# Deformable sampling with one ramp per column instead of a two-step hat, and a new order at the head of the stage

## The chip, the cores and the metric

The program runs on one core of a Trainium2 chip. The metric is the device time of one execution in microseconds; for the kernel before it is the median of three runs. The engines are named as in the profile: PE (TensorE, matmul), PEld (its weight loads), DVE (VectorE), ACT (ScalarE), POOL (GpSimd), SP (SyncE, which here only issues DMAs).

## The reference, cut to what matters

The network has four blocks on an image batch of 8 x 32 x 16 x 16. Only the mixing part of the third block, `_L2_conv_ref`, is touched. It applies `_dcnv4` (a deformable 3 x 3 sampling) twice:

```python
def _dcnv4(t, H, W, Wv, bv, Wom, bom, Wo):
    value = (t @ Wv + bv).reshape(N, H, W, G, Cg)
    om = (t @ Wom + bom).reshape(N, H, W, G, 3 * K)
    offset = om[..., :2 * K].reshape(N, H, W, G, K, 2)
    mask = om[..., 2 * K:]
    ...
    loc_y = ys + ky + offset[..., 1]
    loc_x = xs + kx + offset[..., 0]
    sampled = _bilinear_gather(value, loc_y, loc_x)
    out = (sampled * mask[..., None]).sum(axis=4)
    return out.reshape(N, L, C) @ Wo
```

`_bilinear_gather` weighs the four pixels around a location by `(1 - wy) * (1 - wx)` and so on, and pixels outside the image count as zero. In one dimension that is a sum over all pixels p of `max(0, 1 - |loc - p|) * v[p]`. After the first pass stand a batch normalization and a ReLU, after the second a normalization, the shortcut and a 1 x 1 convolution.

## The kernel before

All five engines have their own hand-written instruction streams; semaphores join them, and no planner or tool changes the order. The stage runs twice (`turn` 0 and 1, called the first and second pass here), each pass over eight images. The text counts images from 1; `b` in the code, steps and spreads count from 0. `K9` = 9 points in `G` = 4 groups make `KG` = 36 locations for a pixel.

**Head of a pass.** PE multiplies the normalized image with the offset weights (L1524). Image 1 lands in bank 4, images 2 to 4 in banks 0 and 1, each on top of the constant `base` (pixel coordinates plus bias), which `based` has put there with three matmuls (L1471, L1473) ahead of time: for the first pass before the normalization, for the second pass at the end of the first. Images 5 to 8 follow into banks 0 and 1 once these have been read, and DVE adds `base` to them (`offsets`, L973). DVE makes the columns `LXA` and rows `LY` of the locations: in `first_points` from the banks, in `points` from SBUF (L984 to L988). A column list has two entries, for the two halves of the image's rows; the one that doesn't apply is pushed far away. ACT copies the masks to `MM` (L622, L629) and spreads the image for the values to `XW` (L619); PE multiplies it to the values of images 1 to 4 in bank 2 (L1533), and DVE adds their bias into `VB` (`values`, L993).

**Column weights.** For each image PE transposes the columns (`turn_points`, L1488), ACT copies them to `LXT` (L579), PE spreads a third of them over 128 lanes into banks 4, 5 and 6 (`spread`, L1497), and ACT forms the hat in two steps (`hats`): `|x - p|` from the banks (L609), then `relu(1 - .)` in SBUF (L612). The next spread waits for the first of the two.

**Row weights.** `HY` holds the weights for nine rows. For images 1 to 4 POOL subtracts the row numbers (`rows_off`, L360) and ACT takes Abs (L597) and `relu(1 - .)` (L601); for images 5 to 8 ACT takes each row by itself (`rows_apart`, L586), at the places in the table `ROWS_AFTER`, and then L601. POOL multiplies by the mask (`masked`, L369).

**Products.** 48 steps in a pass, six to an image. A step is 6 matmuls of PE (`products`, L1514) into two banks, alternately 0, 1 and 2, 3; DVE multiplies them by the row weights (`sample`, L1010, 128 x 864). POOL adds the three thirds (`pairs`, `last`, L377, L386), and DVE reduces the image before in up to five pieces between the samples (`sums`, L1022, L1029, L1037). The values of images 5 to 8 are made in two pieces in the loop (`values_at`, 20 and 16 matmuls). After the last image come the output matmul, the batch statistics and the next pass.

PE runs the loop in the order of `spread_at`, `points_at` and `values_at`, which give the step behind which a spread, a transposition or a piece of values stands.

## Time and profile before

| what | us |
|---|---|
| median of 3 runs (414.03 to 414.76) | 414.09 |
| the profiled execution, its own time | 414.42 |
| its span, first to last instruction | 412.6 |
| busy: PE | 378.3 |
| busy: DVE | 332.2 |
| busy: ACT | 289.0 |
| busy: POOL | 166.4 |

The granted TensorE clock is 0.996 of full speed over the span. The two passes stand at about 143 to 231 us and 231 to 319 us of the span. The times below are starts and durations in that one execution. The busy shares of an engine are averages over stages with different limits, so the stage is read by its order in time.

### The profile page before, as it was taken

To read this page: it belongs to the slowest core of one execution; us is meant where nothing else is said; L and a number is where in the kernel's file an instruction comes from. 1 tells how busy PE (TensorE), PEld (TensorE's weight loads), DVE (VectorE), ACT (ScalarE), POOL (GpSimd) and SP (SyncE) were. 2 spreads that over 40 slices of the span, in tenths; PEclk is the share of its full clock that TensorE was granted. 3 is DMA by queue.
4 is the path that set the end of the run, shared out by engine and by line. 5 is a ranking of instruction groups with operands and counts; after the bars stand their busy time and mean duration, and the time that the engine had idled before them with its cause. 6 is when DMAs were issued, how large, how long until landed. Compare 5 with 4: busy or idle time off the path is not lost.

```text
span 412.6 us, 9850 instructions
## 1 busy us (share of the span) xinstructions
PE 378.3 (92%) x3996; PEld 259.4 (63%) x3996; DVE 332.2 (81%) x658; ACT 289.0 (70%) x514; POOL 166.4 (40%) x142
## 2 busy tenths in 40 slices
PE   6889999899899998899999998999999999999897
PEld 6676932223247756666677665667678786666575
DVE  3799697998973487999999587999996786999451
ACT  3865396998936579997760599977822627999471
POOL 5004100000000069899997378999994050001000
PEclk9999999999999999999999999999999899999999
DMA  7300040000015000000000000000000000000000
GB/s 302 140 3 0 2 98 2 2 0 2 2 37 243 2 2 2 2 2 3 2 2 0 2 2 2 2 2 2 2 2 1 2 2 1 2 2 1 2 2 27
DMA packets 1629, 9.29 MB, mean 23 GB/s; under 512 B 208, under 2 KB 976, under 8 KB 1104
## 3 DMA queue, kind: packets, MB, share of 16 engines
q1 hardware_dynamic: 1440, 8.59, 5.8%
q8 instruction: 32, 0.52, 0.5%
q14 instruction: 13, 0.11, 0.1%
q10 hardware_dynamic: 144, 0.07, 0.1%
HBM read 7.40 MB, written 0.26 MB: 19 GB/s over the span
## 4 chain that ended last, share of the span: by engine, by line
DVE 35%; PE 30%; ACT 14%; POOL 11%; issue 8%; DMA 1%; DVEq 0%; SPq 0%; ACTq 0%
PE bank L1434 6%; PE bank L1153 4%; POOL PRD L377 4%; DVE wb L1010 3%; PE bank L1514 3%; DVE PRD L1010 3%; ACT RINGS L679 3%; ACT RINGS L609 2%; DVE RINGS L908 2%; ACT RINGS L612 2%; DVE RINGS L899 2%; POOL RINGS L407 2%; POOL wb L377 2%; PE bank L1423 2%; PE bank L1497 2%
## 5 line engine op out<-in xcount | busy, mean ns | idle before, releaser
L1514 PE MATMUL bank<-VB,RINGS 64*128 64x144 f32 x1152 | 93.1, 298 | 6.2 <-DVE PRD L1010 3.1
L1514 PEld LDWEIGHTS bank<-VB,RINGS 64*128 64x128 f32 x1152 | 75.6, 186 | 28.1 <-issue 9.8
L1153 PE MATMUL bank<-cst 128*128 128x128 f32 x424 | 61.7, 289 | 0.0
L1153 PEld LDWEIGHTS bank<-cst 128*128 128x128 f32 x424 | 55.2, 200 | 5.5 <-issue 3.0
L360 POOL TENSOR_TENSOR HY<-OM,cst 128x324 f32<-128x324 f32 x16 | 11.6, 749 | 116.5 <-DVE LXA L955 112.6
L1010 DVE TENSOR_TENSOR wb<-bank,HY 128x864 f32<-128x864 f32 x48 | 50.4, 1050 | 5.0 <-PE bank L1514 4.8
L609 ACT ACTIVATE RINGS<-bank,cst 128x768 f32<-128x768 f32 x48 | 42.4, 884 | 15.2 <-PE bank L1497 15.1
L1010 DVE TENSOR_TENSOR PRD<-bank,HY 128x864 f32<-128x864 f32 x48 | 50.1, 1050 | 3.7 <-PE bank L1514 3.7
L612 ACT ACTIVATE RINGS<-RINGS,cst 128x768 f32<-128x768 f32 x48 | 45.0, 937 | 1.6
L550 ACT ACTIVATE RINGS<-PRD,wb 128x2048 f32<-128x2048 f32 (+1 forms) x21 | 39.4, 1918 | 4.5 <-PE bank L1434 3.5
L1434 PE MATMUL bank<-RINGS,cst 128*32 128x512 f32 x336 | 39.7, 594 | 2.4 <-DVE RINGS L908 2.0
L1497 PE MATMUL bank<-RINGS,cst 32*128 32x256 f32 x288 | 34.0, 425 | 4.1 <-ACT RINGS L609 3.9
L377 POOL TENSOR_TENSOR wb<-wb 128x864 f32<-128x864 f32 x16 | 32.3, 2027 | 4.3 <-DVE wb L1010 4.3
L377 POOL TENSOR_TENSOR PRD<-PRD 128x864 f32<-128x864 f32 x16 | 32.5, 2031 | 3.2 <-DVE PRD L1010 3.2
L679 ACT ACTIVATE RINGS<-RINGS,nm 128x256 f32<-128x256 f32 x64 | 31.6, 499 | 1.4 <-DVE nm L1108 1.3
L1434 PEld LDWEIGHTS bank<-RINGS,cst 128*32 128x32 f32 x336 | 10.3, 110 | 28.6 <-issue 18.2
L449 ACT ACTIVATE SQ<-XN 128x256 f32<-128x256 f32 x16 | 6.1, 417 | 30.7 <-DVE XN L744 28.6
L386 POOL TENSOR_TENSOR PRD<-PRD 128x432 f32<-128x432 f32 (+1 forms) x16 | 24.7, 1566 | 0.0
L1108 DVE CUSTOM_DVE_ANT_0 RINGS<-bank,wd 128x256 f32<-128x256 f32 x64 | 23.1, 419 | 1.4 <-PE bank L1641 1.4
L369 POOL TENSOR_TENSOR HY<-HY,OM 128x324 f32<-128x324 f32 x32 | 23.6, 760 | 0.9 <-ACT HY L601 0.9
L386 POOL TENSOR_TENSOR wb<-wb 128x432 f32<-128x432 f32 (+1 forms) x16 | 22.9, 1452 | 0.0
L1434 PE MATMUL bank<-wd,cst 128*32 128x512 f32 x168 | 20.8, 594 | 1.5 <-DVE wd L908 1.5
(280 smaller groups left out, 692.6 us busy)
## 6 DMA issues: line engine op xcount, KB each, us to landing
wd<-in_wd SPq DMA_DIRECT2D x1, 2793.0 KB, 9.5
wb<-in_wb SPq DMA_DIRECT2D x1, 2112.0 KB, 9.8
wc<-in_wc SPq DMA_DIRECT2D x1, 1027.0 KB, 11.8
cst<-in_cst SPq DMA_DIRECT2D x1, 766.0 KB, 5.1
PRD<-PRD SPq DMA_DIRECT2D x1, 324.0 KB, 3.6
PRD<-PRD SPq DMA_DIRECT2D x1, 323.9 KB, 4.7
PRD<-PRD SPq DMA_DIRECT2D x1, 323.8 KB, 4.7
XC<-in_x SPq DMA_DIRECT2D x2, 128.0 KB, 2.4
```

The costliest lines, as they stand in the source:

```text
L369: ins = pool.tensor_tensor(hy, hy, by_point(MM, 2 * b + half), ALU.mult)
L377: pool.tensor_tensor(second, second, first, ALU.add).then_inc(paired, 1)
L386: pool.tensor_tensor(second, second, third, ALU.add).then_inc(paired, 1)
L550: return act.activation(out, x, ACT.Abs, scale=-1.0, bias=view(wb, WB["lw"] + 9 * g + tap, [[1, 1]]))
L609: act.activation(view(HX, hx, [[NPIX, 3], [1, NPIX]]), view(bank[4], 0, [[512, 3], [1, NPIX]]), ACT.Abs, bias=cv("mx", 1)).then_inc(abs_do ...
L612: act.activation(view(HX, hx, [[1, 3 * NPIX]]), view(HX, hx, [[1, 3 * NPIX]]), ACT.Relu, scale=-1.0, bias=cv("one", 1)).then_inc(hat_ready, 1)
L679: ins = act.activation(view(SM3, at, [[1, 256]]), view(SM3, at, [[1, 256]]), ACT.Exp, scale=-1.0, bias=nm[:, u:u + 1], accum_out=rs[:, u:u ...
L1010: dve.tensor_tensor(view(prd(i, half), t * TRIO, [[3 * COLS, GP], [6 * NR, CG], [1, 6 * NR]]), view(bank[q % 2 * 2], 0, [[512, GP], [6 * N ...
L1153: pe.matmul(bk[:, 0:P], ident, ident, start=True, stop=True)
L1434: ins = pe.matmul(bank[2][32 * j:32 * j + 32, :], cv(rep, 32, 28 - 4 * g), two_images(slot, j), start=(n == 0), stop=(n == len(PE_JOBS) - ...
L1497: pe.matmul(bank[4 + quad][:, 0:NPIX], cv("select", P, t * P, 32 * quad, 32), view(LXT, i % 2 * NPIX, [[1, NPIX]], 32 * quad, 32), start=T ...
L1514: ins = pe.matmul(view(bank[q % 2 * 2 + gp], k3 * NR, [[3 * NR, 2 * CG], [1, NR]]), view(HX, b % 2 * HXN + (3 * t + k3) * NPIX + half * P, ...
```

## The change

- The values are multiplied from second differences of the image along a row instead of the image itself. ACT copies the image into `XP`, which has two zero columns at the left; POOL subtracts twice (`second_differences`: `XD`, then `XW`). The weight of a column is then one ramp `relu(loc + 1 - p)`, one ACT instruction straight from the banks (L648), and the `Abs` and the semaphore `abs_done` are gone. A location right of the image is taken care of by the mask: ACT forms `relu(16 - loc)` (`right_edge`, in place of the mask copies), DVE takes the smaller of that and 1 and multiplies by the mask (`modulation`). The bias of the values, `BV`, is put on two columns only.
- All four groups of locations (image 1; 2 to 4; 5 to 8 in two halves) are now read by DVE from PSUM. The late groups get banks 3 and 7, and PE puts `base` there by a matmul (`based_late`, L1520): bank 3 in `based`, bank 7 in the head of the pass. `offsets`, with its additions, and `points` from SBUF are gone.
- The values of images 1 to 4 are one block behind `turn_points(0)`, with the ninth row in bank 5. The first spread waits for DVE to have read them; the second stands behind the first product, the two filling matmuls behind it, and the second product waits for `modulation` of the third group. `turn_points(1)` moves from behind step 0 to behind step 2.
- Rows of images 3 and 4 go from POOL (`rows_off`) and Abs over to ACT's `rows_apart` in the table `PAIR_ROWS_AFTER`; that of images 5 to 8 starts later and has seven entries.
- The late values are made in four blocks of 8, 12, 8 and 8 matmuls instead of 20 and 16.

On ACT, at the head of the first pass and in image 1 (`OM` holds locations and masks, a `RINGS` output that reads `bank` is `LXT` or the column weights), before:

```order
L619 ACTIVATE RINGS<-XNC 128x288 x2
L622 ACTIVATE OM<-bank 128x72
L579 ACTIVATE RINGS<-bank 96x256
L629 ACTIVATE OM<-bank 128x2x3x36
L597 ACTIVATE HY<-HY 128x648
L601 ACTIVATE HY<-HY,cst 128x648
L609 ACTIVATE RINGS<-bank,cst 128x768
L612 ACTIVATE RINGS<-RINGS,cst 128x768
L609 ACTIVATE RINGS<-bank,cst 128x768
L612 ACTIVATE RINGS<-RINGS,cst 128x768
```

and after:

```order
L656 ACTIVATE RINGS<-XNC 128x16x16 x2
L614 ACTIVATE OM<-bank,cst 128x72
L607 ACTIVATE RINGS<-bank,cst 96x256
L633 ACTIVATE HY<-HY 128x648
L614 ACTIVATE OM<-bank,cst 128x2x3x36
L640 ACTIVATE HY<-HY,cst 128x648
L648 ACTIVATE RINGS<-bank,cst 128x768
L614 ACTIVATE OM<-bank,cst 128x4x36
L648 ACTIVATE RINGS<-bank,cst 128x768
L614 ACTIVATE OM<-bank,cst 128x4x36
L622 ACTIVATE HY<-OM,cst 128x4x3x12 x2
L648 ACTIVATE RINGS<-bank,cst 128x768
```

The second instruction of each third is gone, the copies of masks became the four `right_edge` instructions, and two rows of images 3 and 4 stand ahead of the last third.

On PE, from the second group of offsets to the second product of image 1, before:

```order
L1524 MATMUL bank<-wc,XNC 128x324 x2
L1533 MATMUL bank<-wc,RINGS 32x64 x16
L1488 MATMUL bank<-cst,LXA 96x128 x2
L1533 MATMUL bank<-wc,RINGS 32x64 x20
L1497 MATMUL bank<-RINGS,cst 128x256 x3
L1524 MATMUL bank<-wc,XNC 128x432 x2
L1153 MATMUL bank<-cst 128x128 x2
L1497 MATMUL bank<-RINGS,cst 128x256 x3
L1514 MATMUL bank<-VB,RINGS 128x16x9 x6
L1488 MATMUL bank<-cst,LXA 96x128 x2
```

and after:

```order
L1578 MATMUL bank<-wc,XNC 128x324 x2
L1520 MATMUL bank<-base,cst 128x432
L1537 MATMUL bank<-cst,LXA 96x128 x2
L1587 MATMUL bank<-wc,RINGS 32x64 x36
L1578 MATMUL bank<-wc,XNC 128x432
L1549 MATMUL bank<-RINGS,cst 128x256 x3
L1578 MATMUL bank<-wc,XNC 128x432
L1568 MATMUL bank<-VB,RINGS 128x16x9 x6
L1549 MATMUL bank<-RINGS,cst 128x256 x3
L1194 MATMUL bank<-cst 128x128 x2
L1568 MATMUL bank<-VB,RINGS 128x16x9 x6
```

One matmul of `base` stands ahead of the transposition, the values are in one block, and the second spread and the filling matmuls moved from ahead of the first product to behind it.

On PE, from the statistics of the first pass to the offsets of the second, before:

```order
L1153 MATMUL bank<-cst 128x128 x6
L1598 MATMUL bank<-c,cst 128x1 x2
L1471 MATMUL bank<-base,cst 128x216
L1473 MATMUL bank<-base,cst 128x324 x2
L1524 MATMUL bank<-wc,YC 128x108 x2
L1524 MATMUL bank<-wc,YC 128x324 x2
```

and after:

```order
L1194 MATMUL bank<-cst 128x128 x6
L1651 MATMUL bank<-c,cst 128x1 x2
L1512 MATMUL bank<-base,cst 128x216
L1514 MATMUL bank<-base,cst 128x324 x2
L1520 MATMUL bank<-base,cst 128x432
L1578 MATMUL bank<-wc,YC 128x108 x2
L1578 MATMUL bank<-wc,YC 128x324 x2
```

One matmul of 432 columns stands between `base` and the offsets.

The diff, cut to its core:

```diff
-ROWS_AFTER = {(0, 1): (0, 1), (1, 1): (1, 2), (1, 2): (2, 3), (2, 0): (3, 4), (2, 1): (4, 5), (2, 2): (5, 6), (3, 0): (6, 7),
-              (3, 1): (7, 8), (3, 2): (8, 9)}
+PAIR_ROWS_AFTER = {(0, 1): (0, 2), (0, 2): (2, 5), (1, 0): (5, 7), (1, 1): (7, 9)}
+ROWS_AFTER = {(1, 2): (0, 2), (2, 0): (2, 3), (2, 1): (3, 4), (2, 2): (4, 5), (3, 0): (5, 6), (3, 1): (6, 7), (3, 2): (7, 9)}
...
+        POINTS = ((0, 1, 0, 2, bank[4], 3 * KG), (1, B4 - 1, 0, 2, bank[0], 512), (B4, B4, 0, 1, bank[3], 0), (B4, B4, 1, 1, bank[7], 0))
...
+            def second_differences(turn, bh):
+                n = NBH * turn + bh + 1
+                xp, xd = bh * HH * XPW, bh * HH * (XPW - 1)
+                pool.wait_ge(xp_ready, n)
+                shifted = lambda s: view(XP, xp + s, [[XPW, HH], [1, XPW - 1]])
+                pool.tensor_tensor(view(XD, xd, [[XPW - 1, HH], [1, XPW - 1]]), shifted(1), shifted(0), ALU.subtract).then_inc(xd_ready, 1)
+                pool.wait_ge(xd_ready, n)
+                after(pool, val_done, VALUE_PIECES * turn)
+                shifted = lambda s: view(XD, xd + s, [[XPW - 1, NR], [7 * (XPW - 1), NA], [1, WW]])
+                pool.tensor_tensor(view(XW, bh * NR * NA * WW, [[NA * WW, NR], [WW, NA], [1, WW]]), shifted(1), shifted(0),
+                                   ALU.subtract).then_inc(xw_ready, 1)
...
             for turn in range(2):
+                second_differences(turn, 0)
                 rows_off(turn, 0)
                 rows_off(turn, 1)
                 masked(turn, 0)
-                rows_off(turn, 2)
-                rows_off(turn, 3)
+                second_differences(turn, 1)
...
-                act.activation(view(LXT, i % 2 * NPIX, [[1, NPIX]], n=LXW), bank[7][0:LXW, 0:NPIX],
-                               ACT.Copy).then_inc(lxt_ready, 1)
+                act.activation(view(LXT, i % 2 * NPIX, [[1, NPIX]], n=LXW), bank[7 if i % B else 6][0:LXW, 0:NPIX], ACT.Relu,
+                               scale=-1.0, bias=cst[0:LXW, CST["last"]:CST["last"] + 1]).then_inc(lxt_ready, 1)
...
+            def right_edge(turn, group):
+                b, count, first, halves, bk, half_step = POINTS[group]
+                act.wait_ge(lxa_ready, grouped(turn, group))
+                act.activation(view(LX, (2 * b + first) * KG, [[KG, halves], [2 * KG, count], [1, KG]]),
+                               view(bk, 0, [[half_step, halves], [3 * KG, count], [1, KG]]), ACT.Relu, scale=-1.0,
+                               bias=cv("past", 1)).then_inc(edge_ready, 1)
...
-                act.activation(view(HX, hx, [[NPIX, 3], [1, NPIX]]), view(bank[4], 0, [[512, 3], [1, NPIX]]), ACT.Abs,
-                               bias=cv("mx", 1)).then_inc(abs_done, 1)
-                act.wait_ge(abs_done, 3 * i + t + 1)
-                act.activation(view(HX, hx, [[1, 3 * NPIX]]), view(HX, hx, [[1, 3 * NPIX]]), ACT.Relu, scale=-1.0,
-                               bias=cv("one", 1)).then_inc(hat_ready, 1)
+                act.activation(view(HX, hx, [[NPIX, 3], [1, NPIX]]), view(bank[4], 0, [[512, 3], [1, NPIX]]), ACT.Relu, scale=-1.0,
+                               bias=cv("mx", 1)).then_inc(hat_ready, 1)
...
+            def modulation(turn, group):
+                b, count, first, halves, bk, half_step = POINTS[group]
+                dve.wait_ge(edge_ready, grouped(turn, group))
+                for half in range(halves):
+                    at = (2 * b + first + half) * KG
+                    ins = dve.scalar_tensor_tensor(view(MM, at, [[2 * KG, count], [1, KG]]), view(LX, at, [[2 * KG, count], [1, KG]]), 1.0,
+                                                   view(bk, half * half_step + 2 * KG, [[3 * KG, count], [1, KG]]), ALU.min, ALU.mult)
+                ins.then_inc(mm_ready, 1)
...
-                first_points(turn, bank[4], 3 * KG, 0, 1)
-                first_points(turn, bank[0], 512, 1, B4 - 1)
+                points(turn, 0)
+                points(turn, 1)
+                modulation(turn, 0)
                 values(turn)
-                offsets(turn, 0)
-                offsets(turn, 1)
-                points(B4, B4)
+                modulation(turn, 1)
+                points(turn, 2)
+                points(turn, 3)
+                modulation(turn, 2)
                 for b in range(B):
                     i = B * turn + b
                     for u in range(IMQ):
                         sample(i, *divmod(u, 2))
+                        if b == 0 and u == 0:
+                            modulation(turn, 3)
...
+                based_late(bank[3], 0)
...
+                if b == 1:
+                    pe.wait_ge(mm_ready, grouped(turn, 3))
...
-                after(pe, abs_done, 3 * i + t)
+                after(pe, hat_ready, 3 * i + t)
+                if k == 0:
+                    pe.wait_ge(mm_ready, grouped(turn, 0))
+                    pe.wait_ge(val_used, VALUE_PIECES * turn + 1)
...
                 if n == 0:
-                    pe.wait_ge(om_used, 2 * turn + 2)
-                    pe.wait_ge(val_used, VALUE_PIECES * turn + 1)
+                    pe.wait_ge(mm_ready, grouped(turn, 1))
+                if n == 1:
+                    keep_warm(bank[2], FILL_HATS)
+                    pe.wait_ge(mm_ready, grouped(turn, 2))
...
-                spread_at = {1: 2, 3: 3, 5: 4, 6: 5}
+                spread_at = {0: 1, 1: 2, 3: 3, 5: 4, 6: 5}
                 spread_at.update({2 * k - 5: k for k in range(6, 3 * B)})
-                values_at = {2 * IMQ + 1: 0, 3 * IMQ + 1: 1}
-                points_at = {0: 1}
+                values_at = {2 * IMQ: (0, 0, 2), 2 * IMQ + 1: (0, 2, 5), 3 * IMQ: (1, 5, 7), 3 * IMQ + 1: (1, 7, NR)}
+                points_at = {2: 1}
```

## Rows read from the trace of the kernel before

**Rows 1.** The page's costliest groups: line, tiles, count | busy us, mean ns | idle before

```profile
L609 ACT ACTIVATE RINGS<-bank,cst 128x768 f32<-128x768 f32 x48 | 42.4, 884 | 15.2 <-PE bank L1497 15.1
...
L612 ACT ACTIVATE RINGS<-RINGS,cst 128x768 f32<-128x768 f32 x48 | 45.0, 937 | 1.6
```

**Rows 2.** Stretches of the first pass: length; busy us of PE, PEld, DVE, ACT, POOL; clock, DMA

```profile
152.70:180.00 27.30, 24.60 (x322) 18.15 (x320) 23.46 (x30) 26.61 (x38) 24.37 (x20) 1.00 0.01 2
180.00:222.65 42.65, 40.03 (x477) 30.20 (x478) 42.23 (x57) 27.87 (x35) 41.73 (x29) 1.00 0.01 2
```

**Rows 3.** Timeline of DVE, first pass: start, us, line, operation [idle before <- releaser]

```profile
146.15 0.44 DVE L963 SCALAR_TENSOR_TENSOR OM<-AM,bank 128x108 f32<-128x108 f32 x2
...
147.40 0.75 DVE L993 TENSOR_TENSOR VB<-bank,wc 128x576 f32<-128x576 f32 x1
...
152.70 2.02 DVE L1010 TENSOR_TENSOR PRD<-bank,HY 128x864 f32<-128x864 f32 x2
...
160.53 1.06 DVE L1010 TENSOR_TENSOR wb<-bank,HY 128x864 f32<-128x864 f32 x1 [0.69 <-PE bank L1514]
...
164.83 1.06 DVE L1010 TENSOR_TENSOR wb<-bank,HY 128x864 f32<-128x864 f32 x1 [1.04 <-PE bank L1514]
...
171.04 1.06 DVE L1010 TENSOR_TENSOR PRD<-bank,HY 128x864 f32<-128x864 f32 x1 [0.74 <-PE bank L1514]
...
183.60 1.06 DVE L1010 TENSOR_TENSOR wb<-bank,HY 128x864 f32<-128x864 f32 x1 [0.42 <-PE bank L1514]
...
189.32 1.05 DVE L1010 TENSOR_TENSOR PRD<-bank,HY 128x864 f32<-128x864 f32 x1
...
222.65 2.13 DVE L1037 TENSOR_REDUCE SMT<-wb 128x8 f32<-128x432 f32 x4
```

**Rows 4.** Timeline of ACT, first pass

```profile
143.62 0.77 ACT L619 ACTIVATE RINGS<-XNC 128x288 f32<-128x288 f32 x2
...
170.25 0.84 ACT L586 ACTIVATE HY<-OM,cst 128x288 f32<-128x288 f32 x1
170.87 0.85 ACT L609 ACTIVATE RINGS<-bank,cst 128x768 f32<-128x768 f32 x1
...
188.33 0.90 ACT L609 ACTIVATE RINGS<-bank,cst 128x768 f32<-128x768 f32 x1 [1.20 <-PE bank L1497]
```

**Rows 5.** Timeline of PE, first pass (a fp32 matmul shows as two records)

```profile
143.30 1.77 PE L1524 MATMUL bank<-wc,XNC 128*128 128x108 f32 x8
...
145.94 0.77 PE L1533 MATMUL bank<-wc,RINGS 128*32 128x64 f32 x40
146.63 0.71 PE L1497 MATMUL bank<-RINGS,cst 32*128 32x256 f32 x6
147.97 1.69 PE L1524 MATMUL bank<-wc,XNC 128*128 128x432 f32 x4 [0.62 <-DVE LXA L955]
149.49 0.61 PE L1153 MATMUL bank<-cst 128*128 128x128 f32 x4
...
151.18 1.00 PE L1514 MATMUL bank<-VB,RINGS 64*128 64x144 f32 x12 [0.17 <-ACT RINGS L612]
152.12 0.42 PE L1488 MATMUL bank<-cst,LXA 128*96 128x128 f32 x2
```

**Rows 6.** Timeline of POOL, first pass

```profile
145.61 1.46 POOL L360 TENSOR_TENSOR HY<-OM,cst 128x324 f32<-128x324 f32 x2 [103.30 <-DVE LXA L955]
...
193.40 2.03 POOL L377 TENSOR_TENSOR PRD<-PRD 128x864 f32<-128x864 f32 x1 [0.18 <-DVE PRD L1010]
...
201.86 2.03 POOL L377 TENSOR_TENSOR wb<-wb 128x864 f32<-128x864 f32 x1
```

**Rows 7.** One POOL line's instructions: duration ns min/median/max

```profile
L407 POOL TENSOR_TENSOR RINGS<-RINGS x12: 722/918/1174, 36.9 to 335.7; 128x256 f32<-128x256 f32 x12
```

**Rows 8.** Chain of waits where the second pass begins: start, us, what

```profile
230.06 1.09 PE bank L1473 x4
231.15 0.44 PE bank L1524 x4
```

More of the change, by code:

```diff
@@ new lines, in modulation @@
+            def modulation(turn, group):
+                b, count, first, halves, bk, half_step = POINTS[group]
+                dve.wait_ge(edge_ready, grouped(turn, group))
+                for half in range(halves):
+                    at = (2 * b + first + half) * KG
+                    ins = dve.scalar_tensor_tensor(view(MM, at, [[2 * KG, count], [1, KG]]), view(LX, at, [[2 * KG, count], [1, KG]]), 1.0,
+                                                   view(bk, half * half_step + 2 * KG, [[3 * KG, count], [1, KG]]), ALU.min, ALU.mult)
+                ins.then_inc(mm_ready, 1)
@@ L996, in value_piece @@
+                ins.then_inc(val_used, 1)
             def value_piece(turn, piece):
@@ L1474, in based, with based_late @@
                               skip_group_check=True)
+                based_late(bank[3], 0)
+            def based_late(bk, half):
+                pe.matmul(bk[:, 0:12 * KG], ident, view(base, half * 3 * KG, [[0, 4], [1, 3 * KG]]), start=True, stop=False,
+                          skip_group_check=True)
             based()
```

164 lines of the change are left out of this document (84 added, 80 removed).

## The prediction

> **What bounds the kernel now.** The page's busy shares name no engine for this stage, so I read it in stretches. In the later part of a pass, 180.00 to 222.65 [rows 2], DVE is busy 42.23 of 42.65 us and POOL 41.73: DVE sets the pace, POOL is as good as level with it. In the earlier part, 152.70 to 180.00 [rows 2], ACT is the full one, 26.61 of 27.30, and DVE has 23.46. DVE's timeline gives the pace: images 5 to 8 take (222.65 - 189.32)/4 = 8.33 us each [rows 3]. Four reductions take 2.13, so one is 0.51 from start to start, and a sample is (8.33 - 5 x 0.51)/6 = 0.96. From the first sample at 152.70 to image 5 at 189.32 are 36.6 us. The work in them is 5.8 (image 1, no reductions) + 3 x 8.33 + 0.7 (two late pieces of bias, together one L993 of 0.75 less its tail) = 31.5. So DVE stands still for 5.1 us in a pass ahead of image 5, behind PE, which mostly waits for ACT: 1.04 at 164.83, 0.74 at 171.04, 0.42 at 183.60 are the larger pieces [rows 3]. After 189.32 nothing is to be had unless DVE or POOL get less work, and they don't.
>
> **The change on ACT.** 48 second steps of the hat (937 ns) go, and the first steps (884 ns) become the ramps [rows 1]: some 22 us less in each pass. Added are nine rows of half the size for images 3 and 4. The trace has them only for four images: 0.84, next start 0.62 later [rows 4]. Half of it, by the part that scales with elements, is 0.35; the bounds are 0.31 and 0.62. So 3.2 us come back (2.8 to 5.6). After image 4 ACT waits already (1.20 at 188.33, [rows 4]), so there the saving costs and brings nothing. In images 1 to 4 it can bring at most the 5.1.
> For these rows the Trainium skill (ScalarE: Activation LUTs, What ACT_TABLE_LOAD costs) says that an ACTIVATE with a pointer bias takes about 280 ns plus 0.833 ns an element. For 288 elements that would be 0.52, where the row shows 0.84, so the trace doesn't agree for this strided output. By the page the half row would be an estimated 0.40, 0.31 from start to start, which is my lower bound.
>
> **The head of a pass.** The costs, from the start of an item to that of the next: 40 records of values 0.69, so 72 take 1.25; a spread 0.64; 432 columns 0.76 (two up to 149.49); two filling matmuls 0.5; a transposition of one image 0.42 less the tail that the others show, 0.35; a step 0.93 [rows 5]. From a spread to ACT's start I take 0.87 and from a ramp's start to PE 0.95 (0.90 long, [rows 4]).
> PE: offsets end at 145.0, `base` for bank 7 to 145.76, transposition 146.1, values 147.4, third group of offsets 148.15. The first spread, which began at 146.63 [rows 5], now waits until DVE has read the values. DVE is unchanged up to 147.40 [rows 3]. Then two masks of 36 (0.2), the values in two pieces (0.15 + 0.68), done at 148.45. So the spread starts at 148.5, the ramp at 149.4, and step 0 at 150.3 instead of 151.18 [rows 5]: only one ACT step is left between them. Behind it come the items that stood ahead: spread 1 and the filling, so step 1 at 152.4, where it was 152.47. DVE meanwhile: masks of the second group 0.4, two groups of late locations with five links each. A pair of 108 elements takes 0.44 [rows 3], one of 144 about 0.3 with its link: 1.4 a group. Masks 0.25. The first sample starts at about 151.9 (152.70 before), and the second is bound by step 1. POOL's new passes lie between ACT's copy of the first half (L619's place: 143.62 and half of 0.77, so 144.0 [rows 4]) and L360 at 145.61 [rows 6]. At L360's rate, 0.75 for 324 elements [rows 6], they take 0.63 + 0.67, and PE wants the result at 146.1: covered.
>
> **Images 1 to 4.** PE goes on without waiting: steps 1 to 5 (4.65), spreads 2 and 3 (1.3), two transpositions (0.7) bring it to 159.05. Spread 4 then waits for nothing or 0.2, since the ramp before it stands on ACT behind the rows and the two steps for image 2. Step 6 starts at 159.7, its sample at 160.9, against 160.53 [rows 3]: 0.4 late, because PE now does two items after step 0 that it used to do before. Then ACT's relief shows. Spreads 5 and 6 need 0.87 + 0.95 each between them; step 8's sample comes at 164.6 (164.83), and from there DVE has its next step ready each time: image 3 at 170.0 instead of 171.04 [rows 3]. In image 3 the split values still cost 0.27. In image 4 the 0.42 at 183.60 goes, since only 8 of the 16 matmuls stand ahead of the step. Image 5 at 187.65 instead of 189.32: **1.65 us less in a pass.** Half rows of 0.62 would delay image 2 by 0.5, and rows of 0.31 bring 0.1: 1.1 to 1.8.
>
> **Does it reach the end of the pass?** POOL starts on image 5 at 193.40 after 0.18 of waiting and needs 8.46 an image, back to back [rows 6]. Its work starts behind the third sample of an image, so it moves with DVE by 1.65 and is still no later than DVE: the end moves by 1.65. The four half subtractions that it loses are replaced by the differences of images 5 to 8 (1.3), which lie ahead of step 0.
>
> **Between the passes.** `based` gets one matmul of 432 columns. In the chain of waits PE is the last there, 1.09 for two matmuls of 324 and then the offsets at 231.15 [rows 8]. So 0.76 comes on the path, once. Ahead of the first pass PE waits for DVE after its filling matmuls by 0.6, which hides 0.6 of the same 0.76, and the second pair of transpositions waits for DVE longer still: nothing.
>
> **The sum.** 2 x 1.65 - 0.76 = 2.5. The profiled execution, 414.42 with a span of 412.6, would be 411.9, and the median 414.09 becomes **411.6**. From 1.1 to 1.8 in a pass and 0.5 to 0.8 between them: 411.2 to 412.7.
>
> **Rivals.**
> *PE leaves more room than I count.* If the handovers of image 2 are shorter than mine, DVE could run without a stop from step 1. It has 5.1 us of waiting and 0.8 at the head, but POOL limits it: POOL must do 8.46 an image from its first pair, and in the early stretch it has only 27.30 - 24.37 = 2.9 us to give [rows 2]. So 2.9 a pass, less 0.76: 409.1. For it speaks that ACT was full in that stretch [rows 2]; against it that PE is busy 24.60 of 27.30 in it already.
> *ACT was not what held the loop.* Then PE's order decides: the 0.4 that step 6 is late stays, and only the 0.42 of the late values comes. Nothing in a pass, 0.76 between: 414.9; with half of the relief (0.8 a pass) 413.3. For it: PE's 24.60 again. Against: the waits of PE for ACT at these places.
> *Slower: POOL's differences hold the head.* Values, and behind them spread 0, wait for two POOL passes in series; `rows_off` stands behind them, and the ramp of image 1 behind ACT's row steps. This is covered up to about 1.8 us for both passes. POOL's L407, 256 elements, takes 0.72 to 1.17 [rows 7]. At the worst of it the two take 2.55: 0.75 late in each pass, and the gain falls to 1.0. From 3.1 it is gone, and at 4 us the time is 414.09 - 2.5 + 2 x 2.2 = 416.0, at 3.6 us 415.2. Strided reads of 16 out of 17 columns are not in the trace.
> The Trainium skill (SBUF — State Buffer, Who interferes with whom) says that DVE and GpSimd hold each other up only where DVE uses the shared ports, as with two SBUF inputs. DVE's instructions at this place read one input from PSUM. By the page the passes would keep L360's rate and the gain stays 2.5; L407's spread shows that POOL can be slower than that.
>
> **Chances.** The sum holds: 0.57. More room: 0.13. ACT not the limit: 0.17, of it 0.06 still faster by over the bound, 0.08 within it, 0.03 slower. Slower by the head: 0.13. About 0.2%, or 0.83 us, is what a measurement of this kernel can tell from no change. Faster by more than that: 0.57 + 0.13 + 0.06 = 0.76; within: 0.08 + 0.05 (a head that is late by 1.1 to 1.6 a pass) = 0.13; slower: 0.03 + 0.08 = 0.11. The range goes from 409.5 to 414.0: it takes in my bounds, most of the better case and the half-relief of the second rival, and leaves out some 2 in 10.
>
> **What the new profile would show.** Right: ramps of about 0.9 and ACT under 70% busy in the early stretch; step 0 about 0.9 earlier and step 6 a little later; image 5 some 1.6 earlier, counted from the first offsets of its pass; POOL without a stop from image 5; 0.76 more on PE between `base` and the offsets. Wrong: PE waiting at the values for POOL, step 1 waiting for `modulation` of the third group beyond 152.4, half rows of 0.6, or DVE's stops of image 2 as long as before with ACT idle.

## The result, and the profile after

The changed kernel takes 413.61 us (median of 20 runs, 412.68 to 414.04), the kernel before 414.23 (20 runs). The ratio is 0.9979, with a 95% interval of 0.9972 to 0.9986: faster by 0.21%. The means (413.52 and 414.36) differ by 0.84 us, the medians by 0.62. The forecast was 411.6. The sign is as forecast; of the 2.5 us a quarter came in the medians, and 0.97 in the stage that the change touches, as follows.

The profiled execution has a span of 411.9, before 412.6. I count the stage from DVE's first instruction on the locations of the first pass (144.10 before, 144.29 after; L996 in the kernel after) to its first reduction of the normalization behind the second pass (320.06 and 319.28). That is 175.96 before and 174.99 after: 0.97 less. Behind the stage both take the same time (92.57 and 92.58 to the end of the span). The 0.19 by which the stage starts later arises in the first 10 us of the program, in work that the diff doesn't touch; more on it at the end.

The page of the kernel after, its line of busy times and the group of the ramps (columns as in [rows 1]):

```profile
PE 382.5 (93%) x4004; PEld 260.8 (63%) x4004; DVE 333.3 (81%) x678; ACT 254.8 (62%) x484; POOL 166.6 (40%) x144
...
L648 ACT ACTIVATE RINGS<-bank,cst 128x768 f32<-128x768 f32 x48 | 43.2, 899 | 45.0 <-PE bank L1549 45.0
```

There is no group for a second step any more, and ACT's busy time over the whole program is 62% of the span (254.8 us, 289.0 before). The ramps take 899 ns each.

Busy time by stretch, the kernel after. The two stretches are those of [rows 2], 0.19 later, as the start of the pass is:

```profile
152.89:180.19 27.30, 26.33 (x348) 19.26 (x349) 23.87 (x31) 22.63 (x38) 22.36 (x16) 1.00 0.01 2
180.19:222.84 42.65, 40.32 (x465) 30.44 (x464) 42.46 (x59) 16.05 (x21) 41.94 (x30) 1.00 0.01 2
```

The columns are PE, PEld, DVE, ACT, POOL. In the early stretch ACT has 22.63 us where it had 26.61, and PE is the full one now, with 26.33 of 27.30 where it had 24.60 [rows 2]. DVE comes to 23.87 against 23.46, only 0.41 more. In the later stretch ACT is down to 16.05, and DVE (42.46) and POOL (41.94) are as full as before.

DVE's timeline of the kernel after, the rows that answer to [rows 3] (start, us, engine, line, operation, tiles, count, idle time before and its releaser); a line like 152.09 is a sample, DVE's part of a step; 152.09 belongs to step 0, 161.33 to step 6, 165.00 to step 8, 170.40 to step 12, 171.87 and 173.73 to steps 13 and 14, 181.00 and 182.75 to steps 19 and 20, 188.48 to step 24, 301.21 to step 42 of the second pass:

```profile
144.29 0.23 DVE L996 TENSOR_SCALAR AM<-bank 128x72 f32<-128x72 f32 x1 [1.29 <-PE bank L1578]
...
152.09 1.05 DVE L1047 TENSOR_TENSOR PRD<-bank,HY 128x864 f32<-128x864 f32 x1
...
161.33 1.06 DVE L1047 TENSOR_TENSOR wb<-bank,HY 128x864 f32<-128x864 f32 x1 [0.72 <-PE bank L1568]
...
165.00 1.06 DVE L1047 TENSOR_TENSOR wb<-bank,HY 128x864 f32<-128x864 f32 x1 [0.26 <-PE bank L1568]
...
170.40 1.05 DVE L1047 TENSOR_TENSOR PRD<-bank,HY 128x864 f32<-128x864 f32 x1
...
171.87 1.05 DVE L1047 TENSOR_TENSOR PRD<-bank,HY 128x864 f32<-128x864 f32 x1
...
173.73 1.06 DVE L1047 TENSOR_TENSOR PRD<-bank,HY 128x864 f32<-128x864 f32 x1 [0.30 <-PE bank L1568]
...
181.00 1.05 DVE L1047 TENSOR_TENSOR wb<-bank,HY 128x864 f32<-128x864 f32 x1
...
182.75 1.06 DVE L1047 TENSOR_TENSOR wb<-bank,HY 128x864 f32<-128x864 f32 x1 [0.19 <-PE bank L1568]
...
188.48 1.05 DVE L1047 TENSOR_TENSOR PRD<-bank,HY 128x864 f32<-128x864 f32 x1
...
301.21 1.06 DVE L1047 TENSOR_TENSOR wb<-bank,HY 128x864 f32<-128x864 f32 x1 [0.18 <-issue]
```

ACT and PE of the kernel after at the head of the first pass, and PE in image 3, against [rows 4] and [rows 5]:

```profile
149.54 0.90 ACT L648 ACTIVATE RINGS<-bank,cst 128x768 f32<-128x768 f32 x1 [0.52 <-PE bank L1549]
...
153.31 0.87 ACT L622 ACTIVATE HY<-OM,cst 128x144 f32<-128x144 f32 x2
...
156.05 1.18 ACT L622 ACTIVATE HY<-OM,cst 128x144 f32<-128x144 f32 x3
```

```profile
145.10 0.89 PE L1520 MATMUL bank<-base,cst 128*128 128x432 f32 x2
...
146.14 1.21 PE L1587 MATMUL bank<-wc,RINGS 128*32 128x64 f32 x72
...
148.75 0.71 PE L1549 MATMUL bank<-RINGS,cst 32*128 32x256 f32 x6 [0.48 <-DVE VB L1029]
...
150.49 1.01 PE L1568 MATMUL bank<-VB,RINGS 64*128 64x144 f32 x12
151.43 0.71 PE L1549 MATMUL bank<-RINGS,cst 32*128 32x256 f32 x6
152.07 0.71 PE L1194 MATMUL bank<-cst 128*128 128x128 f32 x4
152.71 1.00 PE L1568 MATMUL bank<-VB,RINGS 64*128 64x144 f32 x12
...
169.16 1.00 PE L1568 MATMUL bank<-VB,RINGS 64*128 64x144 f32 x12
170.09 0.43 PE L1587 MATMUL bank<-wc,RINGS 128*32 128x64 f32 x16
170.53 1.00 PE L1568 MATMUL bank<-VB,RINGS 64*128 64x144 f32 x12
171.47 0.71 PE L1549 MATMUL bank<-RINGS,cst 32*128 32x256 f32 x6
172.11 0.54 PE L1587 MATMUL bank<-wc,RINGS 128*32 128x64 f32 x24
172.58 1.74 PE L1568 MATMUL bank<-VB,RINGS 64*128 64x144 f32 x24
```

The ramp of step 0 goes straight to the product: 149.54 + 0.90, and PE starts at 150.49. The values (146.14) no longer wait for anything. In image 2 the wait ahead of its first step is as before (0.72 at 161.33, 0.69 before), the next is 0.27, and that at 165.00 is 0.26 where 1.04 stood. Image 3 starts without a wait, where 0.74 stood. In images 3 and 4, 0.30 at 173.73 and 0.19 at 182.75 remain.

POOL's timeline (against [rows 6]) and the chain of waits between the passes (against [rows 8]), kernel after:

```profile
144.30 0.64 POOL L388 TENSOR_TENSOR RINGS<-RINGS 128x272 f32<-128x272 f32 x1 [21.66 <-ACT RINGS L656]
145.02 0.68 POOL L392 TENSOR_TENSOR RINGS<-RINGS 128x288 f32<-128x288 f32 x1
...
192.55 2.02 POOL L400 TENSOR_TENSOR PRD<-PRD 128x864 f32<-128x864 f32 x1 [0.19 <-DVE PRD L1047]
```

```profile
229.21 1.09 PE bank L1514 x4
230.30 0.72 PE bank L1520 x2
```

The first pass of differences starts at 144.30 and the second ends at 145.70, ahead of PE's values at 146.14: hidden. From image 5 on (192.55, after 0.19) POOL doesn't stop until the last image. Between the passes the new product of `base` has 0.72 us on the chain, behind 1.09 as before.

Counted from the first location instruction of its own pass, so that the start drops out, the samples begin at:

| step (first sample of) | before | forecast | after | before, pass 2 | after, pass 2 |
|---|---|---|---|---|---|
| 0 (image 1) | 8.60 | 7.8 | 7.80 | 8.60 | 7.81 |
| 6 (image 2) | 16.43 | 16.8 | 17.04 | 16.51 | 17.12 |
| 8 | 20.73 | 20.5 | 20.71 | 21.19 | 20.91 |
| 12 (image 3) | 26.94 | 25.9 | 26.11 | 27.04 | 26.31 |
| 24 (image 5) | 45.22 | 43.55 | 44.19 | 45.31 | 44.39 |
| 47 (the last) | 77.59 | 75.9 | 76.56 | 77.68 | 77.03 |

So the first pass gains 1.03 and the second 0.92 at image 5 but 0.65 at its end. From the last sample of the first pass to the first location instruction of the second it is 10.00 before and 10.71 after. 1.03 + 0.65 - 0.71 = 0.97, which is the stage's gain.

### The profile page after: what moved, and what is told of

The parts are those of the page before. It is cut to its first block, busy times and chain, and to the rows that moved or that the text cites. A ratio compares the mean times of both kernels' runs of the same rounds, so it can differ in the third digit from the quotient of the medians.

```text
span 411.9 us, 9880 instructions
## 1 busy us (share of the span) xinstructions
PE 382.5 (93%) x4004; PEld 260.8 (63%) x4004; DVE 333.3 (81%) x678; ACT 254.8 (62%) x484; POOL 166.6 (40%) x144
## 4 chain that ended last, share of the span: by engine, by line
DVE 28%; PE 26%; POOL 25%; issue 12%; ACT 9%; DMA 1%; DVEq 0%; SPq 0%; POOLq 0%; ACTq 0%
POOL PRD L400 7%; PE bank L1475 6%; POOL wb L400 6%; PE bank L1194 4%; POOL HY L379 4%; POOL PRD L409 3%; POOL wb L409 2%; ACT RINGS L715 2%; DVE RINGS L944 2%; DVE RINGS L935 2%; DVE wb L1047 2%; POOL RINGS L430 2%; PE bank L1464 2%; ACT RINGS L516 2%; DVE RINGS L1158 2%
## 5 line engine op out<-in xcount | busy, mean ns | idle before, releaser
L1568 PE MATMUL bank<-VB,RINGS 64*128 64x144 f32 x1152 | 94.1, 299 | 5.0 <-DVE PRD L1047 2.3
L648 ACT ACTIVATE RINGS<-bank,cst 128x768 f32<-128x768 f32 x48 | 43.2, 899 | 45.0 <-PE bank L1549 45.0
L622 ACT ACTIVATE HY<-OM,cst 128x144 f32<-128x144 f32 (+1 forms) x36 | 21.7, 688 | 0.0
```

Of the source, the lines that this page charges most:

```text
L648: act.activation(view(HX, hx, [[NPIX, 3], [1, NPIX]]), view(bank[4], 0, [[512, 3], [1, NPIX]]), ACT.Relu, scale=-1.0, bias=cv("mx", 1)).th ...
L1568: ins = pe.matmul(view(bank[q % 2 * 2 + gp], k3 * NR, [[3 * NR, 2 * CG], [1, NR]]), view(HX, b % 2 * HXN + (3 * t + k3) * NPIX + half * P, ...
```

## The experiments

In all of them the stage is counted as above. Ratios are to the kernel before as measured together with each group (medians 414.10 for e1 to e4, 414.33 for e5 to e7 and a2, 414.07 for e8 to e11). A gain in the stage is read from one traced execution of each kernel. "Against after" is the stage against the 174.99 of the kernel after.

| run | median, us | ratio to before (95%) | stage, us | against after |
|---|---|---|---|---|
| e1, two steps of the hat | 422.41 | 1.0193 (1.0179 to 1.0207) | 183.69 | +8.70 |
| e2, base early | 412.57 | 0.9958 (0.9944 to 0.9971) | 174.32 | -0.67 |
| e3, no filling | 412.52 | 0.9960 (0.9947 to 0.9972) | 174.37 | -0.62 |
| e4, late values in two | 414.01 | 0.9998 (0.9989 to 1.0007) | 175.88 | +0.89 |
| e5, rows back on POOL | 413.02 | 0.9959 (0.9947 to 0.9972) | 174.65 | -0.34 |
| e6, values spaced evenly | 412.05 | 0.9939 (0.9926 to 0.9951) | 173.64 | -1.35 |
| e7 = e2 + e3 + e6 | 410.42 | 0.9901 (0.9886 to 0.9916) | 172.32 | -2.67 |
| a2, the change again | 413.00 | 0.9965 (0.9952 to 0.9977) | 175.00 | +0.01 |
| e8 = e7 + e5 | 410.51 | 0.9906 (0.9893 to 0.9920) | 171.97 | -3.02 |
| e9 = e8, POOL lighter | 410.03 | 0.9901 (0.9888 to 0.9915) | 171.97 | -3.02 |
| e10, spread 1 first | 413.07 | 0.9981 (0.9971 to 0.9991) | 175.19 | +0.20 |
| e11 = e8, spreads later | 410.56 | 0.9916 (0.9902 to 0.9929) | 172.61 | -2.38 |

### e1: a second step of the hat again

Only the load of ACT is put back, in the new order. The added step copies the ramp onto itself, at the cost of the second step that the change removed.

```diff
-                               bias=cv("mx", 1)).then_inc(hat_ready, 1)
+                               bias=cv("mx", 1)).then_inc(ramp_done, 1)
+                act.wait_ge(ramp_done, 3 * i + t + 1)
+                act.activation(view(HX, hx, [[1, 3 * NPIX]]), view(HX, hx, [[1, 3 * NPIX]]), ACT.Relu, scale=1.0,
+                               bias=cv("zero", 1)).then_inc(hat_ready, 1)
```

> The changed kernel with a second, idle ACT step put back behind each ramp (a Relu in SBUF of 768 columns, 0.94 us, that changes nothing); the next spread waits for the first step, the products for the second, as before the change. Everything else of the change stays. Theory A (the single ramp frees ACT, and that is what the change earns; the new order at the head earns nothing by itself): ACT is full again in images 1 to 4 and the time is 417 to 419, above both kernels. Theory B (PE's order and POOL's pace hold the loop, ACT has slack to give): within 1 us of the changed kernel, 413.6 to 414.6.

Measured: 1.9% slower than before, the stage 8.70 longer than after. DVE's timeline of e1 at steps 4, 6 and 8 (idle time before in brackets):

```profile
159.31 1.06 DVE L1050 TENSOR_TENSOR PRD<-bank,HY 128x864 f32<-128x864 f32 x1 [1.02 <-PE bank L1571]
...
162.91 1.06 DVE L1050 TENSOR_TENSOR wb<-bank,HY 128x864 f32<-128x864 f32 x1 [1.25 <-PE bank L1571]
...
167.77 1.06 DVE L1050 TENSOR_TENSOR wb<-bank,HY 128x864 f32<-128x864 f32 x1 [1.16 <-PE bank L1571]
```

The waits that were 0.52, 0.72 and 0.26 after the change are 1.02, 1.25 and 1.16, and step 12 comes at 30.11 instead of 26.11. So a second step on ACT holds image 2, and without the relief the new order would have been a loss of 7.7 us against before. The theory that ACT wasn't the holder falls. The time lies above the 417 to 419 that was expected. The first pass is 4.00 longer than after, the second 4.67. In the second, and in the stage of no other run, the granted clock is at its lower level (1.2 GHz, 0.50) for 3.4 us, from 257.4 on (PE had been busy 1.32 of the 2.30 us before), and DVE waits 2.49 ahead of step 8 where it waits 1.16 in the first pass. So some 0.7 of the 8.70 goes with the clock, and 2 x 4.0 is the better price of the second step.

### e2: the new product of `base` in another place

```diff
-                based_late(bank[3], 0)
...
+            based_late(bank[3], 0)
...
-                keep_warm(bank[5], FILL_BN[0])
+                if turn == 0:
+                    pe.wait_ge(mean_ready, turn + 1)
+                    based_late(bank[3], 0)
+                    keep_warm(bank[5], 3)
+                else:
+                    keep_warm(bank[5], FILL_BN[0])
```

It leaves `based`. Ahead of the first pass it stands behind it as before; ahead of the second it stands where PE waits for the statistics anyway, in place of filling matmuls.

> The changed kernel, but the 432-column matmul of the base for bank 3 of the second pass stands earlier, among the filling matmuls ahead of the batch statistics (three of the six fillings stay), instead of between the statistics and the second pass's offsets. Theory A (that matmul lies on the path, 0.73 us, once): 412.9. Theory B (ACT's normalization of the image ends last there anyway): 413.6, no change.

Measured: the stage 0.67 shorter, all of it between the passes; the steps within each pass agree with the change to 0.01. PE's timeline of e2 ahead of the second pass:

```profile
226.55 0.89 PE L1519 MATMUL bank<-base,cst 128*128 128x432 f32 x2
227.28 0.83 PE L1194 MATMUL bank<-cst 128*128 128x128 f32 x6
```

The product at 226.55 now lies where ACT and DVE work on the statistics, and three of the six filling matmuls stand behind it. So the term of 0.76 is real: moving the matmul gives 0.67 back, and the distance between the passes had grown by 0.71.

### e3: the filling matmuls of the head left out

```diff
-                    keep_warm(bank[2], FILL_HATS)
```

> The changed kernel without the two filling matmuls that now stand behind spread 1 in each pass (0.64 us on PE). Theory A (PE is the last in image 1, so an item less there moves all that follows): 0.45 a pass, 412.7; in the trace step 6 starts 0.45 earlier. Theory B (POOL's 8.45 us an image catches up with DVE's 8.33 behind image 5, so an earlier image 5 is given back): image 5 is earlier, the end of the pass is not, 413.5. Theory C (the granted clock falls without the filling): 414 or more, and the clock shows it.

Measured: the stage 0.62 shorter. Step 6 comes at 16.69 instead of 17.04 (0.35) and at 16.84 instead of 17.12 in the second pass (0.28), and both gains reach the end. The item takes 0.64 on PE (152.07 to 152.71 in the rows of PE above), and 0.45 a pass had been expected; only about half of the 0.64 reaches step 6. Where the rest is lost was not followed up. The granted clock stays at full speed without these matmuls (1.00 over this run).

### e4: late values in two blocks, as before

```diff
-                values_at = {2 * IMQ: (0, 0, 2), 2 * IMQ + 1: (0, 2, 5), 3 * IMQ: (1, 5, 7), 3 * IMQ + 1: (1, 7, NR)}
+                values_at = {2 * IMQ + 1: (0, 0, 5), 3 * IMQ + 1: (1, 5, NR)}
```

> The changed kernel with the late values in two blocks of 20 and 16 matmuls, as before the change, instead of four. Theory A (the split is worth what the trace shows, DVE's wait in image 4 of 0.19 instead of 0.42, that in image 3 being the same): 0.1 to 0.3 a pass slower, 413.9 to 414.2. Theory B (the wait only moves to another place): 413.6.

Measured: the stage 0.89 longer than after, at 0.9998 of before. Up to step 12 nothing differs (26.09), step 24 comes 0.43 later; the waits are 0.53 at step 14 and 0.42 at step 20, where the change has 0.30 and 0.19. So the four blocks earn 0.43 a pass against two in this order, more than the 0.1 to 0.3 expected. In the old order two blocks cost less (0.27 at step 14): from step 12 to 24 it is 18.53 in e4 and 18.28 before. That PE has less of a lead now would explain this; no run separates it.

### e5: rows of images 3 and 4 back on POOL

```diff
-PAIR_ROWS_AFTER = {(0, 1): (0, 2), (0, 2): (2, 5), (1, 0): (5, 7), (1, 1): (7, 9)}
+PAIR_ROWS_AFTER = {}
...
                 second_differences(turn, 1)
+                rows_off(turn, 2)
+                rows_off(turn, 3)
```

> The changed kernel with the rows of images 3 and 4 taken back from ACT (18 half-size instructions less) to POOL (four subtractions a pass, 2.9 us, at the head, where POOL now stands still for 4.6 us ahead of its first pair) and ACT's Abs (two more a pass). Theory A (ACT's small instructions ahead of the ramps of image 2 hold PE: in the trace the ramp of its first third starts 1.2 us after its spread is ready, and PE waits 0.19 for each of the next two): 0.2 to 0.5 a pass faster, 412.7 to 413.3. Theory B (PE alone is the last there): 413.7, no change. If it is slower, the rows on ACT were worth their place: above 414.

Measured: the stage 0.34 shorter, with step 6 at 16.85 instead of 17.04 and the rest following. POOL stands still for 1.74 ahead of its first pair where it stood 4.55 in the kernel after, and no later image is held by it. Moving these rows to ACT cost 0.17 a pass: this part of the change was a small loss.

### e6: the four blocks of values with a product between them

```diff
-                values_at = {2 * IMQ: (0, 0, 2), 2 * IMQ + 1: (0, 2, 5), 3 * IMQ: (1, 5, 7), 3 * IMQ + 1: (1, 7, NR)}
+                values_at = {2 * IMQ: (0, 0, 3), 2 * IMQ + 2: (0, 3, 5), 3 * IMQ: (1, 5, 7), 3 * IMQ + 2: (1, 7, NR)}
```

> The changed kernel with the late values of images 5 to 8 in the same four blocks, but the second of each pair one step later, behind a step with no spread behind it (12 and 8 matmuls behind steps 12 and 14, 8 and 8 behind steps 18 and 20). Theory A (what is left of DVE's waits at steps 14 and 20, 0.38 and 0.28 us longer than its own work, is the spread and the block standing together between two products): both waits go, 0.65 a pass, 412.3. Theory B (POOL, 8.45 us an image, takes over as soon as DVE is earlier): image 5 is 0.65 earlier, the end of the pass under 0.3, 413.0 or more.

Measured: the stage 1.35 shorter, 0.69 in the first pass and 0.68 in the second, all of it between steps 12 and 24. PE's and DVE's timelines of e6 around step 14:

```profile
168.64 1.00 PE L1568 MATMUL bank<-VB,RINGS 64*128 64x144 f32 x12
169.58 0.54 PE L1587 MATMUL bank<-wc,RINGS 128*32 128x64 f32 x24
170.05 1.00 PE L1568 MATMUL bank<-VB,RINGS 64*128 64x144 f32 x12
170.99 0.71 PE L1549 MATMUL bank<-RINGS,cst 32*128 32x256 f32 x6
171.62 1.01 PE L1568 MATMUL bank<-VB,RINGS 64*128 64x144 f32 x12
172.56 0.43 PE L1587 MATMUL bank<-wc,RINGS 128*32 128x64 f32 x16
```

```profile
172.83 1.04 DVE L1047 TENSOR_TENSOR PRD<-bank,HY 128x864 f32<-128x864 f32 x1
```

In the kernel after, the blocks of 8 matmuls (170.09, 16 records) and 12 (172.11, 24 records) stand with one product and one spread between them, so step 14's product starts at 172.58, 2.05 behind step 13's and 3.42 behind step 12's (169.16), where DVE needs 2 x 1.47 = 2.94. In e6 the second block stands one product further on. Step 14's product starts 1.57 behind the one before it, 2.98 behind step 12's (168.64), and its sample starts without idle time. The same holds at step 20.

### e7 and a2: three of them together, and the change once more

e7 has the edits of e2, e3 and e6 on the changed kernel; a2 has no edit.

> Three edits on the changed kernel together: the base for bank 3 ahead of the statistics, no filling behind spread 1, and the late values behind even steps. Theory A (the three lie one after the other on DVE's path and add): 0.66 + 0.64 + 1.3 = 2.6 us under the changed kernel, 411.0. Theory B (POOL becomes the last behind image 5, its waits there being only some 0.9 us in a pass): under 2 us, 411.8 or more, and POOL shows no waits from image 3 on.

> The changed kernel as it is, on the same chip as the three others, to compare them with: 413.6. Every theory expects the same; its trace also shows whether the stages ahead of the first pass, which the change doesn't touch, start the pass at the same time each time (144.3 in the first trace of it, 143.7 to 144.1 in five others).

Measured: e7 stands 2.67 below the kernel after, where e2, e3 and e6 add up to 0.67 + 0.62 + 1.35 = 2.64. So the three gains add. At 410.42 it is 1% faster than before.

a2 is the changed kernel unaltered. Its stage is 175.00 against 174.99, and its steps agree with the first trace to 0.02, but its median is 413.00, ratio 0.9965, where the first measurement has 0.9979. Its first pass starts at 143.61, not 144.29. So two measurements of one kernel differ by 0.14% in the ratio while the stage is the same, and the traces settle tenths of a microsecond that the medians don't.

### e8 and e9: rows on POOL as well, and a lighter POOL

e8 is e7 with e5's edit. e9 is e8 with the multiplication by the mask left out for one half of images 3 to 8:

```diff
-                for half in range(2):
+                for half in range(2 if b < 2 else 1):
```

> The three edits that added up (410.4) and the rows of images 3 and 4 back on POOL and Abs, which alone brought 0.17 in each pass of the trace. Theory A (ACT's row work ahead of image 2 is on the path with the rest, the effects add): 0.3 under it, 410.1. Theory B (POOL, with 2.9 us more at the head and DVE earlier, is now the last): 410.4 or more.

> The same kernel as e8, with POOL's multiplication by the mask left out for one of the two halves of images 3 to 8 (0.72 us of POOL less in an image; that part of the computation is missing). It asks whether POOL's pace takes part in the time and whether it makes the pause of 0.26 us that DVE shows ahead of step 42 of the second pass in all traces of the changed kernel. Theory A (DVE sets the pace, POOL follows with 0.2 to 0.5 us to spare): the time of e8, 410.1, the pause unchanged. Theory B (POOL sets it behind image 5): 0.3 to 1 us less, the pause gone.

Measured: e8's stage is 0.35 below e7's, as e5 alone gave 0.34. The medians, of two different groups, don't resolve it (ratios 0.9906 and 0.9901). e9's stage is the same as e8's to 0.01, and so are the steps (42.97 and 42.98 at step 24, 75.34 both at the last). POOL then waits 0.55 to 0.96 ahead of every image from the third on. So at e8's pace POOL doesn't bound anything, although it has 41.94 of 42.65 in the later stretch of the kernel after.

### e10: spread 1 ahead of step 0, as before

```diff
+                spread(turn, 1)
-                spread_at = {0: 1, 1: 2, 3: 3, 5: 4, 6: 5}
+                spread_at = {1: 2, 3: 3, 5: 4, 6: 5}
```

> The changed kernel with the second spread of a pass back ahead of the first product. Step 0 then starts about 1.2 us later; step 1 waits, in either order, for PE to have done the same items. Theory A (the earlier step 0 earns nothing, since step 1 and all behind it stand where PE's sum of items puts them): no change against the changed kernel, 413.0 to 413.6, steps 2 to 47 within 0.2 us of it. Theory B (an early step 0 fills DVE and moves the loop): 0.5 to 1.2 us a pass slower, 414.0 or more.

Measured: the stage 0.20 longer than after, 0.1 a pass. PE's timeline of e10 at the head:

```profile
149.53 0.71 PE L1549 MATMUL bank<-RINGS,cst 32*128 32x256 f32 x6 [0.20 <-ACT RINGS L648]
150.17 1.01 PE L1568 MATMUL bank<-VB,RINGS 64*128 64x144 f32 x12
151.11 0.71 PE L1194 MATMUL bank<-cst 128*128 128x128 f32 x4
151.75 1.01 PE L1568 MATMUL bank<-VB,RINGS 64*128 64x144 f32 x12
```

Step 0 comes 0.26 later than after (8.06), and the sample of step 1 starts 1.57 behind it instead of 1.74. From step 2 on the two kernels differ by 0.1. Step 0 moved by only 0.26, where 1.2 had been expected, so the run says little of what a much earlier step 0 is worth; step 1 comes at the sum of PE's items in either order, as expected.

### e11: the spreads of the later images one step later

```diff
-                spread_at.update({2 * k - 5: k for k in range(6, 3 * B)})
+                spread_at.update({2 * k - 4: k for k in range(6, 3 * B)})
```

On top of e8, with the late values and the turning points moved along.

> The e8 kernel with PE's order in images 2 to 8 changed: each spread from the first of image 3 on one step later, the columns of image 3 transposed two steps later, the late values behind odd steps. Theory A (DVE's waits of 0.26 at steps 7 and 8 are PE's, which has one spread and one transposition too many there): 0.3 to 0.5 a pass less than e8, 409.3. Theory B (the ramps of image 3 come too late for their products, or POOL takes over): the time of e8 or above it, 410.1 to 411.

Measured: step 6 at 15.95 where e8 has 16.49, step 12 at 25.02 against 25.58. But the stage is 0.64 longer than e8's. DVE's timeline of e11:

```profile
173.37 0.49 DVE L1039 TENSOR_TENSOR VB<-bank,RINGS 128x320 f32<-128x320 f32 x1 [0.22 <-PE bank L1588]
...
213.53 1.06 DVE L1049 TENSOR_TENSOR wb<-bank,HY 128x864 f32<-128x864 f32 x1 [0.34 <-PE bank L1569]
```

DVE waits for the late values at 173.37 and again in step 21, so that at step 24 the lead is gone (42.97, as e8). Then, in the last image, the spread stands right ahead of the product of step 43, which is 1.90 from sample to sample instead of 1.47, and at the last sample e11 is 0.49 behind (75.83 against 75.34), in the second pass 0.16. The 0.3 to 0.5 a pass that one theory expected didn't come. The time lies in the range of the other (410.1 to 411), but the waits in these rows are for PE and not for POOL: what is won ahead of an image is lost where the moved item meets another.

## Why the prediction was right, and where it was wrong

Of the 2.54 forecast for the stage 0.97 came. The step that failed most is the price of the late values in images 3 and 4 (0.43 a pass); the lateness of step 6 was mis-sized (up to step 12 it cost 0.2 in the first pass and 0.3 in the second), and a pause of 0.27 in the second pass was not foreseen. The order below is that of the prediction.

**The head: right.** Step 0 was forecast at 7.8 from the start of the pass and came at 7.80; the values waited for nothing and POOL's differences (0.64 and 0.68, forecast 0.63 and 0.67) were hidden. The rival that they would hold the head didn't come. POOL kept that rate while DVE was busy beside it with instructions that read PSUM and at most one tensor in SBUF. The Trainium skill (SBUF — State Buffer, Who interferes with whom) says that such instructions of DVE don't contend with GpSimd, and the trace agrees. The two late groups of locations took 1.54 and 1.46, forecast 1.4 each.

**ACT's relief: right in mechanism and size.** From step 6 to step 12 the kernel gained 1.44 (10.51 before, 9.07 after), forecast 1.41. e1 shows that this is ACT, and more: putting its load back costs 4.0 in the first pass. That it costs more than the old order lost may come of the half rows on ACT and of PE's smaller lead; this is argued and not shown. One mark that I had set was wrong: ACT is busy 83% of the early stretch and not under 70%. Nine second steps of 0.94 are gone from it and nine half rows of 0.31 were added, which makes 21 us of the 26.61; I hadn't worked it out.

**Half rows: right.** Two take 0.87 and three 1.18 (ACT's rows at 153.31 and 156.05), so one is 0.31 from start to start: the low end of the range. By the two rows a single one is 0.56 long. The estimate by the Trainium skill's figures (ScalarE: Activation LUTs, What ACT_TABLE_LOAD costs) was 0.40, above which the trace lies, and 0.31 from start to start, with which it agrees. e5 adds that they still cost 0.17 a pass.

**Step 6: the lateness mis-sized.** I gave 0.37 (0.4 in the text) and it is 0.61. The filling matmuls take 0.64 and not 0.5 at this place, and the spread ahead of step 6 starts 1.14 behind step 5's product (158.43, 159.57) where a product takes 0.94. I had left this wait at nothing or 0.2; e5, with fewer rows on ACT ahead of that ramp, comes 0.19 earlier. The 0.2 to 0.24 stay up to step 12.

**Images 3 and 4: the step that failed.** "In image 3 the split values still cost 0.27. In image 4 the 0.42 at 183.60 goes, since only 8 of the 16 matmuls stand ahead of the step." It doesn't go. I read the idle times before the samples as the whole of the loss. DVE's samples of steps 13, 14 and 19 in the kernel before (step 20 is the one at 183.60 in [rows 3]):

```profile
172.53 1.05 DVE L1010 TENSOR_TENSOR PRD<-bank,HY 128x864 f32<-128x864 f32 x1
...
174.35 1.06 DVE L1010 TENSOR_TENSOR PRD<-bank,HY 128x864 f32<-128x864 f32 x1 [0.27 <-PE bank L1514]
...
181.62 1.05 DVE L1010 TENSOR_TENSOR wb<-bank,HY 128x864 f32<-128x864 f32 x1
```

From sample to sample, steps 19 to 20 took 1.98 before (181.62, 183.60), which is 0.51 over the 1.47 of a step with its reduction, and take 1.75 now (181.00, 182.75): 0.28 remain. In image 3 the distance from step 13 to 14 was 1.82, 0.35 over, and is 1.86 now (171.87, 173.73), 0.39 over, not 0.27 over. With 0.05 more for the two late additions of the bias this is 0.28 + 0.12 + 0.05 = 0.45, and steps 12 to 24 missed the forecast by 0.43. e6 confirms it from the other side: with the blocks apart both losses go, 0.69 in a pass. I had counted the matmuls ahead of one step, where what decides is how much PE has within two steps: two products, two blocks and a spread, 3.42 against DVE's 2.94.

**The end of the pass: right in the first, wrong in the second.** In the first pass the 1.03 of image 5 is the 1.03 of the last sample. In the second, 0.92 shrinks to 0.65: at step 42 DVE starts 0.27 late. This is the row at 301.21 above, with 0.18 put down to "issue". PE's product (299.71 with 1.01) and POOL's mask (300.36) had been done. It stands there in each of the 13 traces with the new order and not in the kernel before, nor in the first pass of any. e9 shows that it isn't POOL's load. What it is stays open; a lead stands in the last section.

**Between the passes: right.** 0.76 was forecast, 0.71 measured, 0.67 by e2.

**The sum.** Forecast 2 x 1.65 - 0.76 = 2.54. Measured (1.65 - 0.62) + (1.65 - 0.73 - 0.27) - 0.71 = 0.97. The medians differ by 0.62 only. Of the other 0.35, 0.19 is the later start in the traced executions (the spans differ by 412.63 - 411.86 = 0.77, which is 0.97 - 0.19 and a rest of 0.01); the rest is the distance of these two executions from the medians (414.42 against 414.23, 413.66 against 413.61). a2, with 1.33 less than its own before and a start at 143.61, lies on the other side. The last section shows where the start comes from. The mechanism held, and two terms of a few tenths each, counted twice, took more than half of the gain. The time lies outside the bounds of the sum itself (411.2 to 412.7); it lies inside the wider range only because that took in the half relief, which didn't happen. That part is luck. Of the rivals, the half relief (413.3) came nearest in number, but not for its reason: the relief came in full between steps 6 and 12 (1.44 of 1.41).

## What to carry to other kernels

Where a small item is split so that it fits between the steps of a pipeline, place the pieces by the distance between two neighbouring handovers: pieces that stood two products apart cost nothing here, two within the reach of two steps cost 0.28 to 0.39 us a time. When work is taken off one engine in a stretch, the next engine's order decides what of it arrives: of 5.1 us of waiting in a pass the relief with the given order brought 1.03, and two moves of PE's items (e3, e6) another 1.0 a pass. Count waits from start to start of the waiting engine and not by the idle time in front of it, which here was 0.08 to 0.09 short each time: without a wait DVE's next instruction starts before the one ahead has ended (169.43 with 1.05, the next sample at 170.40), and a wait takes that overlap as well.
